# A decoder layer on one core: the feed-forward part computed for the two chosen experts of each batch, with tokens as the stationary operand

**Profile.** How to read it: one execution, slowest core, us unless ns; L and a number is a source line. 1 busy time by engine, 2 the same in 40 slices (tenths; PEclk the granted TensorE clock), 3 DMA queues, 4 the chain that set the end, 5 groups by cost and what they waited for, 6 DMA issues and landing times.

```text
span 750.2 us, 12073 instructions
## 1 busy us (share of the span) xinstructions
PE 716.9 (96%) x3486; PEld 598.3 (80%) x3486; DVE 525.9 (70%) x978; ACT 426.0 (57%) x1684; POOL 356.8 (48%) x331
## 2 busy tenths in 40 slices
PE   6999999989999999999999999999997699999996
PEld 4888778878888888888888888888875577888885
DVE  6877523477777778777877878778786764574536
ACT  4455323567777767767767767767774453323220
POOL 5454421484574474474474474474155559500001
PEclk9999999999999999999999999999997899999998
DMA  9742101456566566556566556565554413100101
GB/s 275 237 162 71 29 28 57 140 160 201 165 201 215 166 185 213 181 171 206 171 186 205 182 177 214 171 178 183 182 170 140 141 43 113 57 1 1 56 1 56
DMA packets 115761, 106.74 MB, mean 142 GB/s; under 512 B 13424, under 2 KB 81520, under 8 KB 115696
## 3 DMA queue, kind: packets, MB, share of 16 engines
q1 hardware_dynamic: 115696, 105.97, 45.0%
HBM read 70.27 MB, written 35.65 MB: 141 GB/s over the span
## 4 chain that ended last, share of the span: by engine, by line
PE 83%; DVE 8%; issue 3%; ACT 2%; DMA 2%; POOL 2%; SPq 1%; POOLq 0%; DVEq 0%; ACTq 0%
PE bank L1259 14%; PE bank L1419 8%; PE bank L1420 7%; PE bank L1421 7%; PE bank L1484 7%; PE bank L1382 7%; PE bank L1384 7%; PE bank L1383 7%; PE bank L1397 7%; PE bank L1269 3%; PE bank L1271 2%; PE bank L1270 2%; POOL k_rstd L529 1%; DMA p_dram<-p_b 1%; PE bank L1302 1%
## 5 line engine op out<-in xcount | busy, mean ns | idle before, releaser
L529 POOL TENSOR_TENSOR q_rstd<-q_ms,neghalf 128x4 f32<-128x4 f32 x64 | 64.5, 1007 | 180.7 <-DVE q_ms L1031 180.3
L778 ACT ACTIVATE sx<-sx,neg_max 128x128 f32<-128x128 f32 x256 | 99.8, 391 | 84.8 <-DVE neg_max L1069 84.8
L1419 PE MATMUL bank<-wo_hi,at_hi 128*128 128x512 f32 x256 | 107.2, 419 | 10.8 <-DVE at_lo L892 10.8
L1420 PE MATMUL bank<-wo_lo,at_hi 128*128 128x512 f32 x256 | 101.9, 398 | 0.0
L1421 PE MATMUL bank<-wo_hi,at_lo 128*128 128x512 f32 x256 | 101.7, 397 | 0.0
L786 ACT ACTIVATE sx<-sx,rsum 128x128 f32<-128x128 f32 x256 | 81.4, 392 | 6.0 <-DVE rsum L1073 6.0
L771 ACT ACTIVATE junk<-bank 128x128 f32<-128x128 f32 x256 | 66.6, 273 | 20.4 <-PE bank L1384 20.2
L1040 DVE TENSOR_TENSOR q_n<-bank,q_rstd 128x512 f32<-128x512 f32 x64 | 44.3, 692 | 40.2 <-POOL q_rstd L529 40.2
L1397 PEld LDWEIGHTS bank<-k_t,q_t 128*128 128x128 f32 x512 | 67.6, 193 | 5.2 <-issue 0.4
L529 POOL TENSOR_TENSOR rstd<-ve,neghalf 128x1 f32<-128x1 f32 (+1 forms) x18 | 11.7, 651 | 124.2 <-DVE ve L1007 118.6
L1382 PE MATMUL bank<-wq_hi_a,x_hi 128*128 128x512 f32 x176 | 68.8, 391 | 1.5 <-DVE x_lo L892 1.5
(11 more groups left out here) (176 smaller groups left out, 1880.0 us busy)
## 6 DMA issues: line engine op xcount, KB each, us to landing
q_dram<-q_b SPq DMA_DIRECT2D x64, 256.0 KB, 2.2
q_t<-q_dram SPq DMA_DIRECT2D x256, 64.0 KB, 2.1
p_dram<-p_b SPq DMA_DIRECT2D x64, 256.0 KB, 2.2
pt<-p_dram SPq DMA_DIRECT2D x256, 64.0 KB, 2.0
raw<-wq_t SPq DMA_DIRECT2D x32, 256.0 KB, 3.1
raw<-wo_t SPq DMA_DIRECT2D x32, 256.0 KB, 3.2
raw<-w SPq DMA_DIRECT2D x24, 256.0 KB, 2.7
cols<-x_cols SPq DMA_DIRECT2D x8, 256.0 KB, 3.1
```

The lines of the kernel that those rows point to most:

```text
L529: return pool.tensor_tensor(dst, src, neghalf[:, 0:n], ALU.pow)
L778: ins = act.activation(sx[:, h, :], sx[:, h, :], ACT.Exp, bias=neg_max[:, h:h + 1], accum_out=esum[:, h:h + 1])
L1419: pe.matmul(pb[4][:], at_hi[:, h, :], hi, start=(h == 0), stop=False)
L1420: pe.matmul(pb[4][:], at_hi[:, h, :], lo, start=False, stop=False)
```

**Old kernel.**

| | before |
|---|---|
| median of 3 runs | 750.99 us |
| profiled execution | 751.91 us, its span 750.2 us |
| TensorE (PE) busy | 716.9 us (96%), 3486 matmuls |
| VectorE (DVE) busy | 525.9 us (70%) |
| ScalarE (ACT) busy | 426.0 us (57%) |
| GpSimd (POOL) busy | 356.8 us (48%) |
| chain that ended last | PE 83%, DVE 8%, issue 3%, ACT 2%, DMA 2%, POOL 2% |
| mean granted clock of PE | 0.986 of full speed |

**Computes.**

```python
router_input = concatenate([h, modality_ratio], axis=-1)      # ratio: one number per batch
gate_scores  = softmax(router_input @ gate_w + gate_b)        # (8, 128, 3)
top_val, top_idx = top_k(gate_scores, 2)
top_val = top_val / (sum(top_val) + 1e-08)
pre = einsum('bsd,edf->ebsf', h, w1) + b1                     # w1: (3, 512, 512)
act = stack([tanh(pre[0]), gelu(pre[1]), silu(pre[2])])
expert_out = einsum('ebsf,efd->ebsd', act, w2) + b2           # w2: (3, 512, 512)
for i in range(2):
    j = top_idx[:, 0, i]            # token 0 of a batch chooses the expert for all its tokens
    moe_out += top_val[..., i] * expert_out[j, batch]
x = layernorm(x + moe_out)
```

**Change tried.** The router now runs in two halves, the first of them between the last attention steps, and its choice of experts for each batch is written as integers. The feed-forward part becomes 16 slots (8 batches x 2 chosen experts). TensorE reads the chosen expert's number into a register (`load_expert`) and takes the weights at a column that depends on it, as the moving operand; the tokens of one batch are the stationary one. The result has tokens on the partitions, so the biases are added by a matmul of their own (4 rows deep) in each product, ScalarE makes a tanh and a gelu with a scale from the choice, VectorE joins them (silu is made of a tanh), and the hidden values are transposed on TensorE (`turn_hidden`) before `output`. The first slot of a batch takes expert 0 or 1, the second 1 or 2, so a block of weights is only usable when all three experts' blocks of the same rows are there: the blocks are now loaded and split in the order of rows (`FF`), straight into their places. Seven of the 24 blocks are loaded and split during the attention loop.

The core of the diff:

```diff
+        W1_ORDER = (3, 4, 5, 6, 0, 1, 2, 7)
+        w_hi, w_lo, w_raw = {}, {}, {}
+        for w, where, order in ((0, "wq_hi_a", W1_ORDER), (1, "x_hi", tuple(range(2 * KT)))):
+            for k in range(KT):
+                w_hi[w, k] = over(f"w{w}_hi{k}", where, [P, E * D], F32R, 4 * E * D * order[2 * k])
+                w_lo[w, k] = over(f"w{w}_lo{k}", where, [P, E * D], F32R, 4 * E * D * order[2 * k + 1])
+                w_raw[w, k] = over(f"w{w}_raw{k}", where, [P, E * D], F32, 4 * E * D * order[2 * k + 1])
...
-        FF = [(w, e, k) for e in range(E) for w in (0, 1) for k in range(KT)]
+        FF = [(0, e, k) for k in range(2) for e in range(E)] + [(0, 0, 3)]
+        EARLY = len(FF)
+        FF += [(0, e, 2) for e in range(E)] + [(0, 1, 3)]
+        FF += [(1, e, k) for k in range(2) for e in range(E)] + [(0, 2, 3)]
+        FF += [(1, e, k) for k in range(2, KT) for e in range(E)]
         ff_index = {wek: n for n, wek in enumerate(FF)}
+        FF_EARLY = {24: (0, 24), 32: (1, 24), 40: (2, 32), 48: (3, 48), 53: (4, 48), 56: (5, 56), 57: (6, 56)}
...
                 for n in range(first, end):
                     w, e, k = FF[n]
-                    after(sp, s.ff_lo_done, n - 3)
-                    sp.dma_start(raw[:, n % 4, :], (w1, w2)[w][e, k * P:(k + 1) * P, :]).then_inc(s.ff_dma[n % 4], 16)
+                    sp.dma_start(w_raw[w, k][:, bass.ts(e, D)], (w1, w2)[w][e, k * P:(k + 1) * P, :]).then_inc(s.ff_dma[n], 16)
...
-                if i == NT - 6:
-                    sp.wait_ge(s.wq_lo_done, 4 * G)
+                if i in FF_EARLY:
+                    n, steps = FF_EARLY[i]
+                    sp.wait_ge(s.s_done, steps)
+                    if n == EARLY - 1:
+                        sp.wait_ge(s.q_done, NT - B)
+                    load_ff(n, n + 1)
+                if i == NT - 4:
+                    sp.wait_ge(s.q_done, NT)
+                    sp.wait_ge(s.s_done, NT - 4)
+                    load_ff(EARLY, EARLY + 4)
...
                 if i == NT - 3:
-                    load_ff(4, 6)
+                    load_ff(EARLY + 4, EARLY + 7)
                 if i == NT - 2:
-                    load_ff(6, 8)
+                    load_ff(EARLY + 7, EARLY + 10)
             sp.wait_ge(s.s_done, NT)
...
+            load_ff(EARLY + 10, EARLY + 13)
+            sp.wait_ge(s.o_done, NT - B)
+            load_ff(EARLY + 13, len(FF))
...
+                if i - 1 in FF_EARLY:
+                    split_ff(FF_EARLY[i - 1][0], FF_EARLY[i - 1][0] + 1)
                 if last and j >= 3:
-                    if j == 4:
-                        pool.wait_ge(s.q_done, NT)
-                        split_ff(0, 1)
-                    if j >= 5:
-                        split_ff(2 * j - 9, 2 * j - 7)
+                    if j >= 4:
+                        split_ff(2 * j - 1, 2 * j + 1)
                     ln_rsqrt(3 + j - 3, j - 3)
...
+            split_ff(15, 16)
             ln_rsqrt(8, 5)
-            split_ff(8, 9)
+            split_ff(16, 17)
             ln_rsqrt(9, 6)
-            split_ff(9, 10)
+            split_ff(17, 18)
             ln_rsqrt(10, 7)
-            split_ff(10, 12)
-            pool.wait_ge(s.s_done, NT)
-            split_ff(12, 20)
-            pool.wait_ge(s.o_done, NT)
-            split_ff(20, 24)
+            split_ff(18, len(FF))
...
+            def activate(n):
+                b, second = n // 2, n % 2
+                half, row = b // 4, L_SEL + 3 * second
                 act.wait_ge(s.pre_done, n + 1)
-                after(act, s.hid_lo_done, n - 1)
...
+                src = pb[PRE_BANKS[n % 2]][:]
+                scale = lambda r: gt[half][:, r, b % 4:b % 4 + 1]
+                act.activation(tanh_a[n % 2][:], src, ACT.Tanh, scale=scale(row))
+                act.activation(gelu_a[n % 2][:], src, ACT.Gelu, scale=scale(row + 1)).then_inc(s.act_done, 1)
+            def save_hidden(n):
+                act.wait_ge(s.h_turned, n + 1)
+                after(act, s.y_done, n - 1)
+                copy(ht_hi[n % 2][:], pb[TURN_BANK][:].rearrange("p (m t) -> p m t", m=KT)).then_inc(s.hid_hi_done, 1)
...
+            activate(1)
+            for n in range(SLOTS):
+                save_hidden(n)
+                if n < 2:
+                    row_sum(4 + 2 * n)
+                    row_sum(5 + 2 * n)
+                if n == 0:
+                    save_gates(1)
+                if n + 2 < SLOTS:
+                    activate(n + 2)
+                if n == 2:
+                    gate_exp(1)
+                if n == 4:
+                    save_choice(1)
         @block.vector
...
+            def hidden(n):
+                b, second = n // 2, n % 2
+                half, c = b // 4, b % 4
+                src = pb[PRE_BANKS[n % 2]][:]
+                dve.wait_ge(s.act_done, n + 1)
+                after(dve, s.h_turned, n - 1)
+                if second:
+                    link(dve.scalar_tensor_tensor(out=tanh_a[1][:], in0=tanh_a[1][:], scalar=1.0, in1=src,
+                                                  op0=ALU.add, op1=ALU.mult))
+                    dve.scalar_tensor_tensor(out=hid[1][:], in0=tanh_a[1][:], scalar=gt[half][:, L_SEL + 3, c:c + 1],
+                                             in1=gelu_a[1][:], op0=ALU.mult, op1=ALU.add).then_inc(s.hidden, 1)
+                else:
+                    dve.tensor_tensor(hid[0][:], tanh_a[0][:], gelu_a[0][:], ALU.add).then_inc(s.hidden, 1)
+            def hidden_rest(n):
+                dve.wait_ge(s.hid_hi_done, n + 1)
+                src = pb[TURN_BANK][:].rearrange("p (m t) -> p m t", m=KT)
+                rest(ht_lo[n % 2][:], src, ht_hi[n % 2][:]).then_inc(s.hid_lo_done, 1)
...
             ln_apply(8, 5)
-            hid_rest(0, 0)
+            split_bias()
+            pick_rows()
             p_rest(LAST)
             add_o(LAST - 1)
             stats_when_added(B - 2)
             x2_rest(4)
+            logits(0)
...
             attention_rest(LAST)
+            pick(0)
             ln_apply(9, 6)
-            hid_rest(0, 1)
+            top_values(0)
             add_o(LAST)
             stats_when_added(B - 1)
             x2_rest(5)
             ln_apply(10, 7)
-            hid_rest(0, 2)
             x2_rest(6)
-            hid_rest(0, 3)
+            coefficients(0)
+            hidden(0)
             x2_rest(7)
...
+            hidden(1)
+            for n in range(SLOTS):
+                hidden_rest(n)
+                if n:
+                    add_y(n - 1)
+                if n + 2 < SLOTS:
+                    hidden(n + 2)
+                if n == 2:
+                    logits(1)
+                if n == 3:
+                    pick(1)
+                    top_values(1)
+                if n == 5:
+                    coefficients(1)
+                if n and n % 2 == 0:
+                    dve.wait_ge(s.y_added, n)
+                    ln_stats(n // 2 - 1)
+                if n > 2 and n % 2:
+                    ln_apply(11 + n // 2 - 1, n // 2 - 1)
+            add_y(SLOTS - 1)
+            dve.wait_ge(s.y_added, SLOTS)
+            ln_stats(B - 1)
+            ln_apply(18, B - 1)
         @block.tensor
...
-            def before_activation(unit, m):
-                half, e = unit // E, unit % E
-                n = KT * unit + m
-                pe.wait_ge(s.ff_lo_done, ff_index[0, e, KT - 1] + 1)
-                pe.wait_ge(s.x_lo_done, B + 4 + 4 * half)
-                after(pe, s.act_done, n - 1)
-                cols_ = bass.ts(half, HALF_T)
-                three(pb[m % 2][:], [(w1_hi[e][:, k, bass.ts(m, P)], w1_lo[e][:, k, bass.ts(m, P)],
-                                      x2_hi[:, k, cols_], x2_lo[:, k, cols_]) for k in range(KT)]).then_inc(s.pre_done, 1)
...
+            first_column = {}
+            def load_expert(n):
+                b, second = n // 2, n % 2
+                pe.wait_ge(s.picked, b // 4 + 1)
+                e = pe.value_load(expert[b // 4][0:1, second, b % 4:b % 4 + 1], min_val=second, max_val=1 + second)
+                first_column[n] = pe.snap(e * D)
+            def before_activation(n):
+                b = n // 2
+                c = bass.ds(first_column[n], D)
+                tok, out_ap = bass.ts(b, P), pb[PRE_BANKS[n % 2]][:]
+                if n == 0:
+                    pe.wait_ge(s.bias_done, E + 1)
+                pe.wait_ge(s.x_lo_done, B + b + 1)
+                pe.wait_ge(s.choice_saved, b // 4 + 1)
+                after(pe, s.hidden, n - 1)
+                pe.matmul(out_ap, pick_b[0][0:4, :], bias[0:4, c], start=True, stop=False)
+                for k in range(KT):
+                    if n < 2:
+                        pe.wait_ge(s.ff_lo_done, max(ff_index[0, e, k] for e in range(E)) + 1)
+                    hi, lo = w_hi[0, k][:, c], w_lo[0, k][:, c]
+                    pe.matmul(out_ap, x2_hi[:, k, tok], hi, start=False, stop=False)
```

(196 more changed lines are left out.)

239 lines of the change are left out of this document (75 added, 164 removed).

**Outcome.** Change in run time: +4.8%.

The changed kernel takes 788.12 us (median of 4 runs, 785.39 to 789.62), against 751.43 us before on the same chip: 1.048 times the time (95% interval 1.043 to 1.052), 37 us slower. The profiled execution took 789.43 us, its span is 787.7 us.

The account below looks back on a forecast made before the run. TensorE was taken as the feed-forward part's chain: its work falls 30.5 us, start, register reads, router and clock give back 24, a net gain of 6 to 7. Forecast 744 us, 8 times in 10 between 728 and 764.

Parts of the forecast that it names:

- eight blocks ahead: Start of the feed-forward part: GpSimd, eight blocks ahead, takes the nineteenth weight block at about 613, the last comes at about 630.
- the rival: Feed-forward matmuls: register instructions make TensorE's sequencer set the pace, 0.30 us each, 774 us (760 half hidden); slower by over 1%: 0.30.
- The register reads: Ahead of each slot's matmuls: a register read assumed at 0.7 us in 13 slots, 9 us lost.
- The bias matmuls: Feed-forward products: 32 added bias matmuls, which still move 512 columns, at 0.227 us each like the others.
- The matmuls: Feed-forward part: 576 matmuls, 130.6 us, become 384 plus 32 for the biases, 416 x 0.227 = 94.3 us.
- the transposes: Feed-forward part: 16 added groups of four on TensorE, 0.36 us each, 5.8 us.
- The start: First feed-forward products wait for weight blocks: some 52 matmuls done at 632 where about 80 had been, 7 us lost.
- The second half's router: Its chain sits between slots; with the last two slots waiting for their transposes to be split, 5 us lost.

**Why the prediction was wrong.**

**The main cause.** The 37 us are the attention loop's: its last step starts 34.4 us late, though nothing in its arithmetic was changed. The change moved weight blocks of the feed-forward part into the loop. GpSimd takes its instructions in order and waits there for transfers that SyncE issues late, 54.3 us in all and up to 10.4 us at a time, and behind each wait stands a factor that VectorE needs: the rstd of the next queries, or that of the layer norm. VectorE's waits for the first of them grew from 40.2 to 70.2 us. With the seven splits two steps later, nothing else changed, the kernel took 775.1 us; with the rstd ahead of the splits in the last group too, 768.6; with the seven transfers also issued behind the store of the attention's probabilities and not ahead of it, 763.7. Three edits of order, which leave the work as it is, give back 24.4 of the 36.7 us (788.1 to 763.7). About 12 us remain. In the profile of the last of these kernels, 11.2 us longer than that of the kernel before, 2.3 us of lag stand before the first early block and have no cause shown; about 7 come up to step 58, where at four blocks the rstd of the queries stands behind three splits in GpSimd's program and comes 9.2 to 10.2 us after the one ahead, 8.5 before the change; 2.4 are won back in the last group of steps, and 4.6 lie behind the loop. That the three splits are the whole reason of the 7 us was not tested.

**The step that failed: the sum began where the diff's arithmetic begins.** The prediction summed the feed-forward part and took the early blocks only as a credit, "eight blocks ahead", for its start. It put their price in the loop at nothing and gave no reason. It was 34.4 us. GpSimd was only 48% busy before the change, but that was no slack where its program had to wait in order: the steps of 10.7 to 12.4 us, where 7.0 is usual, come with a block of 2.3 us of work. Taking the 34.4 us off, an estimate, leaves a profiled span of about 753 us, within half a per cent of before: in the stated range, but still without the forecast gain.

**The range and the rival.** The prediction's way to a slower kernel was that matmuls addressed by a register run at the sequencer's pace, 0.30 us each. They did not: they start 0.227 us apart, and with constant columns the kernel took 788.5 us, the same. So the slower kernel came by a way that the prediction did not have, and the one that it had took no part in it.

**The register reads.** The prediction assumed 0.7 us for each of 13 reads of an expert's number, 9 us, without a row. They cost nothing seen: with constants in their place the distance between two slots stayed at 7.17 us.

**The bias matmuls.** The prediction priced 32 of them as ordinary ones, 7.3 us. With them left out a slot took 5.92 us in place of 7.17, 1.25 us for two, and the kernel 16.5 us less (one run): 9.2 us more than the sum had.

**The last attention steps.** From VectorE's mask addition of the last step to the end of the last `project_out`, TensorE's output projection of the attention, it was 25.0 us before and is 30.8 after, 5.8 more, which the sum did not have. VectorE splits the biases between two steps of the attention, and the `pt_lo` that TensorE waits for comes behind it:

```profile
635.04 1.51 DVE L1184 TENSOR_SCALAR bias_hi<-bias_raw,sign 4x512 fp32r<-4x512 f32 x1
...
639.15 0.74 DVE L1187 SCALAR_TENSOR_TENSOR bias<-bias_raw,owns,bias_hi 4x512 fp32r<-4x512 f32 x1
...
640.22 0.67 DVE L928 TENSOR_TENSOR pt_lo<-pt,pt_hi 128x512 fp32r<-128x512 f32 x1
```

Splitting the biases, three pieces of 512 columns on four partitions, takes VectorE 5 us. Putting that and the router's logits behind the attention moved the wait and won nothing: 763.0 against 763.7 us, since the first slot needs them as well.

**What held.** The matmuls fell as counted, at 0.227 us each; the transposes cost about what was said (a slot without the bias is 24 x 0.227 = 5.45 us and 0.47 us for four transposes and their start, where 0.36 was taken). The start did wait for the weight blocks: on the chain GpSimd's splits of the last six stand from 653.6 to 668.6 us, and the tenth w2 matmul of the first slot waited for them:

```profile
668.74 0.47 PE L1630 MATMUL bank<-w_hi,ht_hi 128*128 x1 [1.71 <-POOL w_lo L562]
```

That split ends at 668.6 us, 634.2 with the loop's 34.4 us taken off, where the prediction had about 630. The second half's router held the slots too: two of them took 10.72 and 10.33 us, 6.7 us more than usual together. It stands on the chain, with a table load of ScalarE (the 1.28 us) in it:

```profile
690.60 0.67 issue
691.27 1.28 ACT L890
...
696.98 0.41 PE bank L1578 x2
```

From the last step on, the prediction's sum was 6.5 us less than before and the trace shows 3.1 more. Of the difference of 9.6 us, the bias makes 9.2 and the last steps 5.8, less 9 for the registers: 6 us. The other 3.6 us were not taken apart; the waits for weight blocks and for the router lie in them, and so does the spread of the runs.

**What to carry to other kernels.**

When a change loads something earlier, go through the order of every engine that touches it: at which point the issuer reaches the load, when the data lands (here 2.9 us later), where the consumer stands before it, and which critical small instruction is queued behind. An engine that is 48% busy has no room for a wait in front of the 1 us instruction that everyone needs; let it want the block later (here two steps later gave back 13 us), and put the transfer behind the latency-critical one, not ahead. And price a matmul by its neighbours: one with 4 rows between full ones cost 0.62 us here, not 0.23.

**What the runs showed of the hardware.**

- A 4-row matmul of 512 columns between 128-row ones cost 0.62 us in place of 0.227, and the loads of its weights and of the next ones came late (0.35 and 0.24 us of gap).
- A 256 KB store issued 0.5 us behind a 256 KB load landed after 4.19 us; the median of such stores is 2.2 us. The Trainium skill, page "DMA: Bandwidth & Descriptors", section "Queues, rings and completion order", says that on one DMA engine the descriptors of a ring are taken in order; the trace agrees with that: seven stores behind such loads landed after 3.1 to 4.3 us, and after 2.1 to 3.0 us when they were issued ahead of them. The median over all 64 stores is 2.2 us before and after the change and does not show it.
- Reading a register from SBUF ahead of a slot's matmuls left gaps of 0 to 0.2 us on TensorE; with constants in its place the profile had 305 instructions fewer (11938 in place of 12243), and the time stayed the same (788.5 and 788.1 us).
- After TensorE's wait of 10.06 us the matmuls from 607.7 to 612.0 us started 0.43 us apart and not 0.23; the granted clock from 607 to 612 us was 0.50 of full speed, the lower of its two levels (1.2 and 2.4 GHz). In the stretch from 562.4 to 620 us after the change the mean granted clock was 0.88 and from 620 to 652.9 us 0.84, in the slots behind it, where nothing held them up, 1.00. Before the change the last steps had 0.91 and 0.87.
